# The last batch's two layer norms and its output, in quarters of two tiles on three engines

**Profile.** One profiled execution on the slowest core, in us unless ns is written; L12 is line 12 of the kernel. 1 busy time (PEld: TensorE's weight loads), 2 busy tenths in 40 slices (PEclk: granted clock), 3 DMA queues, 4 the chain that ended last, 5 costly groups with the idle time before them and its releaser, 6 DMA issues.

```text
span 832.6 us, 18217 instructions
## 1 busy us (share of the span) xinstructions
PE 739.2 (89%) x7196; PEld 344.7 (41%) x7200; DVE 304.7 (37%) x694; ACT 630.1 (76%) x811; POOL 137.9 (17%) x146
## 2 busy tenths in 40 slices
PE   3888499999999999999999999999978997999870
PEld 2444133333333333333333333333754755657360
DVE  6698611011011101100110110111865678676674
ACT  3777389999999999999999999997045453573411
POOL 6344230000000000000000000001110244442333
PEclk9999779999999999999999999999979999999995
DMA  5549584266347336514632651500000000001011
GB/s 154 170 152 202 178 153 62 27 91 82 62 49 89 51 39 77 71 29 53 77 44 33 77 68 25 60 0 0 1 0 1 2 0 26 26 1 50 2 50 51
DMA packets 43918, 49.61 MB, mean 60 GB/s; under 512 B 9334, under 2 KB 31295, under 8 KB 43879
## 3 DMA queue, kind: packets, MB, share of 16 engines
q1 hardware_dynamic: 42470, 48.55, 34.2%
q10 hardware_dynamic: 1408, 0.57, 0.3%
HBM read 31.93 MB, written 17.17 MB: 59 GB/s over the span
## 4 chain that ended last, share of the span: by engine, by line
PE 61%; DVE 14%; ACT 10%; issue 9%; DMA 2%; SPq 1%; POOL 1%; another core or an unknown queue 1%; ACTq 0%; POOLq 0%; DVEq 0%
PE psum L1336 23%; PE psum L1320 21%; ACT region L662 7%; PE psum L1453 5%; PE psum L1244 3%; PE psum L1426 2%; DVE region L1049 2%; PE psum L1376 2%; DMA qk_parts<-comb 2%; PE psum L1399 1%; DVE ln_v_stats L795 1%; PE psum L1256 1%; DVE vall L1084 1%; DVE ln_t_stats L795 1%; PE psum L1390 1%
## 5 line engine op out<-in xcount | busy, mean ns | idle before, releaser
L662 ACT ACTIVATE region<-psum 128x1024 f32<-128x1024 f32 x512 | 469.8, 1142 | 8.8 <-PE psum L1320 8.6
L1320 PE MATMUL psum<-region 99*32 99x512 bf16 x4096 | 270.6, 381 | 6.3 <-issue 5.6
L1336 PE MATMUL psum<-region 128*32 128x512 f32 x2048 | 270.4, 600 | 3.1 <-ACT region L662 0.8
L1320 PEld LDWEIGHTS psum<-region 99*32 99x32 bf16 x4096 | 117.3, 96 | 218.8 <-issue 152.2
L959 DVE STREAM_TRANSPOSE region<-psum 128x512 f32<-128x512 f32 x32 | 22.9, 717 | 424.0 <-PE psum L1336 424.0
L1336 PEld LDWEIGHTS psum<-region 128*32 128x32 f32 x2048 | 53.8, 109 | 88.8 <-ACT region L662 55.1
L502 POOL COPY region<-vall 128x512 f32 (+1 forms) x16 | 11.8, 741 | 402.2 <-PE psum L1336 402.2
L1453 PE MATMUL psum<-w,vall 128*128 128x256 f32 x320 | 70.9, 380 | 0.0
L1426 PE MATMUL psum<-region,w 128*128 128x512 f32 x128 | 62.7, 613 | 5.3 <-DVE vall L1084 5.3
L1453 PEld LDWEIGHTS psum<-w,vall 128*128 128x128 f32 x320 | 60.6, 190 | 10.6 <-issue 2.4
L743 ACT ACTIVATE region<-region,shift_v,ln_v_rstd 128x256 f32<-128x256 f32 x32 | 16.6, 590 | 56.1 <-DVE shift_v L1133 56.1
(11 more groups left out here) (145 smaller groups left out, 597.6 us busy)
## 6 DMA issues: line engine op xcount, KB each, us to landing
region<-qk_parts SPq DMA_DIRECT2D x192, 128.0 KB
qk_parts<-comb SPq DMA_DIRECT2D x48, 256.0 KB, 3.2
xall<-in_L_attn_x SPq DMA_DIRECT2D x8, 512.0 KB, 3.5
out<-region SPq DMA_DIRECT2D x8, 512.0 KB, 2.9
w<-in_L_ffn_W SPq DMA_DIRECT2D x1, 512.0 KB
w<-in_L_ffn_W SPq DMA_DIRECT2D x2, 256.0 KB
shift_parts<-zeros SPq DMA_DIRECT2D x1, 384.0 KB, 2.3
region<-shift_parts SPq DMA_DIRECT2D x14, 24.0 KB
```

The lines of the kernel that those rows point to most:

```text
L662: act.activation(probs[:, s % PROBS, :], bank(2 * SLOT[s], 2), ACT.Exp, scale=SCALE).then_inc(exp_done, 1)
L1320: ins = pe.matmul(bank(2 * SLOT[s] + c)[strip:strip + 32, :], krows[g][0:ROWS, j, kt * P + strip:kt * P + strip + 32], qrows[g][0:ROWS, j, ...
L1336: ins = pe.matmul(bank(6 + c)[j * 32:(j + 1) * 32, :], vst[g][:, kt, j, :], probs[:, (m * JH + j) % PROBS, c * CHUNK:(c + 1) * CHUNK], sta ...
```

**Timings so far.**

| what | value |
|---|---|
| time, median of 3 runs | 834.37 us (833.22 to 836.68) |
| profiled execution: time, span in the trace | 834.3 us, 832.6 us |
| busy: TensorE, ScalarE, VectorE, GpSimd | 739.2, 630.1, 304.7, 137.9 us |
| end of the last product (line 1453) | 807.03 us |
| end of GpSimd's last addition (line 525) | 829.07 us |
| store of a half, 512 KB: median from issue to landing | 2.9 us |
| VectorE, multiplication by gamma over four tiles (line 1121) | 1.22 us |
| VectorE, addition of a product to `f`, two tiles (line 1095) | 0.69 us |

**Reference program.**

```python
def block(x):                      # x: 4 x 1024 x 256, float32
    x = x + layernorm(attention(layernorm(x)))     # 16 heads of 16
    x = x + layernorm(ffn(layernorm(x)))
    return x

def ffn(f):                        # gamma, beta: one value per column
    m = mix(f)                     # three neighbouring tokens, weights per column
    h = einsum('bsd,pdm->bspm', m, W1) + b1        # nine paths
    paths = einsum('bspm,pmd->bspd', h, W2) + b2
    scores = tanh(m @ Wo1 + bo1) @ Wo2 + bo2
    chosen = paths of argmax(scores)               # one path per token
    return layernorm(f + chosen) * gamma + beta
```

**Modification.** The last batch's norms and output go in four quarters of two tiles. For quarters 0 to 2 the first norm goes over ScalarE (`quarter_norm`), VectorE (gamma) and GpSimd (beta; for quarter 2 VectorE adds beta), and the second over ScalarE (`quarter_result`) and GpSimd (`quarter_residual`). Quarter 3 stays on VectorE but for the roots, the last addition of `x` included. SyncE stores four quarters in place of two halves. `QT` is 2, `QUARTERS` is 4, and `last_quarter` is a new semaphore. Batches 0 to 2 are unchanged.

```diff
@@ -402,13 +411,19 @@
                         between[k]()
 
-            with sp.Fori(0, B) as b:
+            with sp.Fori(0, B - 1) as b:
                 for h in range(HALVES):
                     sp.wait_ge(res_ready, HALVES * b + h + 1)
                     sp.dma_start(out_d[bass.ds(b, 1), :, h * HT:(h + 1) * HT, :].rearrange("b p t e -> (b p) t e"),
                                  res[:, h * HT:(h + 1) * HT, :]).then_inc(stored[h], 16)
+            for q in range(QUARTERS):
+                if q < QUARTERS - 1:
+                    sp.wait_ge(res_ready, by_quarter(q))
+                else:
+                    sp.wait_ge(last_quarter, 1)
+                sp.dma_start(out_d[B - 1, :, quarter(q), :], res[:, quarter(q), :]).then_inc(stored[q // 2], 16)
             for h in range(HALVES):
-                sp.wait_ge(stored[h], 16 * (B + 1))
+                sp.wait_ge(stored[h], 16 * (B + 2))
 
         @block.gpsimd
@@ -559,24 +574,48 @@
                     inverse_root(ln_y, b + 2, every)
                 if not first:
                     residual(b - 1, 1)
-                half_root(ln_t, b, 0)
                 if not last:
+                    half_root(ln_t, b, 0)
                     layer_shift(b, 0)
                 if ahead:
                     attention_residual(b + 2)
                     inverse_root(ln_r, b + 2, every)
-                if last:
-                    half_root(ln_v, b, 0)
-                    residual(b, 0)
+
+            def quarter_shift(q):
+                inverse_root(ln_t, HALVES * (B - 1) + q, quarter(q))
+                pool.wait_ge(ln_t.rstd_ready, by_quarter(q))
+                pool.tensor_tensor(shift_t[:, quarter(q)], ln_t.mean[:, quarter(q)], ln_t.rstd[:, quarter(q)],
+                                   ALU.mult).then_inc(shift_t_ready, 1)
+
+            def quarter_beta(q):
+                pool.wait_ge(gamma_done, by_quarter(q))
+                part_ = tsb[:, quarter(q), :]
+                pool.tensor_tensor(part_, part_, bet[:, :, :].broadcast_to([P, QT, E]), ALU.add).then_inc(beta_done, 1)
+
+            def quarter_residual(q):
+                pool.wait_ge(w_ready, by_quarter(q))
+                part_ = res[:, quarter(q), :]
+                at = TILES * (B - 1) + q * QT
+                pool.tensor_tensor(part_, part_, xall[:, at:at + QT, :], ALU.add).then_inc(res_ready, 1)
 
             for b in range(2):
                 inverse_root(ln_y, b, every)
                 inverse_root(ln_r, b, every)
             for b in range(B):
                 sequence(b, b == 0, b == B - 1, b < B - 2)
-            half_root(ln_t, B - 1, 1)
-            half_root(ln_v, B - 1, 1)
-            residual(B - 1, 1)
+            quarter_shift(0)
+            quarter_shift(1)
+            quarter_beta(0)
+            quarter_shift(2)
+            quarter_beta(1)
+            inverse_root(ln_v, HALVES * (B - 1), quarter(0))
+            inverse_root(ln_t, HALVES * (B - 1) + 3, quarter(3))
+            inverse_root(ln_v, HALVES * (B - 1) + 1, quarter(1))
+            quarter_residual(0)
+            inverse_root(ln_v, HALVES * (B - 1) + 2, quarter(2))
+            inverse_root(ln_v, HALVES * (B - 1) + 3, quarter(3))
+            quarter_residual(1)
+            quarter_residual(2)
 
         @block.scalar
...
@@ -765,8 +804,6 @@
                     if ahead:
                         scale_attended(b + 2)
                     layer_norm(b, 0)
-                else:
-                    last_norm(b, 0)
 
             for h in range(HALVES):
                 act.sem_inc(stored[h], 16)
@@ -779,12 +816,32 @@
             hidden(0, True)
             for b in range(B):
                 sequence(b, b == 0, b == B - 1, b < B - 2)
-            last_norm(B - 1, 1)
+
+            def quarter_norm(q):
+                act.wait_ge(shift_t_ready, by_quarter(q))
+                for t in range(q * QT, (q + 1) * QT):
+                    ins = act.activation(tsb[:, t, :], tsb[:, t, :], ACT.Identity, bias=shift_t[:, t:t + 1],
+                                         scale=ln_t.rstd[:, t:t + 1])
+                ins.then_inc(normed, 1)
+
+            def quarter_result(q):
+                act.wait_ge(stored[q // 2], 16 * B)
+                act.wait_ge(shift_v_ready, by_quarter(q))
+                for t in range(q * QT, (q + 1) * QT):
+                    ins = act.activation(res[:, t, :], tsb[:, t, :], ACT.Identity, bias=shift_v[:, t:t + 1],
+                                         scale=ln_v.rstd[:, t:t + 1])
+                ins.then_inc(w_ready, 1)
+
+            for q in range(3):
+                quarter_norm(q)
+            for q in range(3):
+                quarter_result(q)
 
         @block.vector
         def _(dve):
-            def statistics(ln, call, n, source, dynamic=False, sign=1.0):
+            def statistics(ln, call, n, source, dynamic=False, sign=1.0, taken=None):
+
                 later = not isinstance(call, int) or call > 0
                 if later:
...
@@ -800,12 +857,14 @@
                 dve.tensor_tensor(ln.m2[:, n], ln.stats[:, n, 2], ln.stats[:, n, 5], ALU.add).then_inc(ln.step, 1)
                 if later:
                     dve.wait_ge(ln.var_ready, call)
+                if taken is None:
+                    taken = call
                 dve.wait_ge(ln.step, LEVELS * call + 2)
                 dve.tensor_scalar(ln.mean[:, n], ln.sum[:, n], sign * 0.5, None, ALU.mult)
                 dve.tensor_tensor(ln.sq[:, n], ln.dif[:, n], ln.dif[:, n], ALU.mult)
                 dve.tensor_scalar(ln.var1[:, n], ln.m2[:, n], 1.0 / E, EPS, ALU.mult, ALU.add).then_inc(ln.step, 1)
                 if later:
-                    dve.wait_ge(ln.rstd_ready, call)
+                    dve.wait_ge(ln.rstd_ready, taken)
                 dve.wait_ge(ln.step, LEVELS * call + 3)
                 dve.scalar_tensor_tensor(ln.var[:, n], ln.sq[:, n], 0.25, ln.var1[:, n], ALU.mult,
                                          ALU.add).then_inc(ln.var_ready, 1)
@@ -1098,22 +1157,7 @@
             def last_stats(b, h):
                 dve.wait_ge(ffn_read, 4 * b + 2 * h + 2)
                 statistics(ln_t, HALVES * b + h, slice(h * HT, (h + 1) * HT), lambda t: tsb[:, t, :],
-                           sign=1.0 if b == B - 1 else -1.0)
-
-            def scaled(b, h):
-
-                dve.wait_ge(ln_t.rstd_ready, HALVES * b + h + 1)
-                for t in range(h * HT, (h + 1) * HT):
-                    ins = dve.scalar_tensor_tensor(tsb[:, t, :], tsb[:, t, :], ln_t.mean[:, t:t + 1], gam[:, 0, :],
-                                                   ALU.subtract, ALU.mult)
-                link(ins)
-
-            def shifted(b, h):
-
-                for t in range(h * HT, (h + 1) * HT):
-                    ins = dve.scalar_tensor_tensor(tsb[:, t, :], tsb[:, t, :], ln_t.rstd[:, t:t + 1], bet[:, 0, :],
-                                                   ALU.mult, ALU.add)
-                link(ins)
+                           sign=-1.0)
 
             def by_gamma(b, h):
                 dve.wait_ge(normed, HALVES * b + h + 1)
@@ -1121,8 +1165,7 @@
                 dve.tensor_tensor(part_, part_, gam[:, :, :].broadcast_to([P, HT, E]), ALU.mult).then_inc(gamma_done, 1)
 
             def scaled_stats(b, h):
-                if b < B - 1:
-                    dve.wait_ge(beta_done, HALVES * b + h + 1)
+                dve.wait_ge(beta_done, HALVES * b + h + 1)
                 statistics(ln_v, HALVES * b + h, slice(h * HT, (h + 1) * HT), lambda t: tsb[:, t, :])
 
             def last_shift(b, h):
@@ -1133,6 +1176,68 @@
                 dve.tensor_tensor(shift_v[:, n], shift_v[:, n],
                                   shift_y[:, bass.ds(b, 1), n].rearrange("p b t -> p (b t)"),
                                   ALU.add).then_inc(shift_v_ready, 1)
+
+            def quarter_stats(ln, q, sign=1.0):
+                statistics(ln, HALVES * (B - 1) + q, quarter(q), lambda t: tsb[:, t, :], sign=sign,
+                           taken=HALVES * (B - 1))
+
+            def added(q):
+                second_residual(B - 1, q, False)
+                dve.wait_ge(ffn_read, 4 * (B - 1) + q + 1)
+                quarter_stats(ln_t, q, 1.0 if q == QUARTERS - 1 else -1.0)
+
+            def quarter_gamma(q):
+                dve.wait_ge(normed, by_quarter(q))
+                part_ = tsb[:, quarter(q), :]
+                dve.tensor_tensor(part_, part_, gam[:, :, :].broadcast_to([P, QT, E]), ALU.mult).then_inc(gamma_done, 1)
+
+            def quarter_shift(q):
+                n = quarter(q)
+                dve.wait_ge(ln_v.rstd_ready, by_quarter(q))
+                link(dve.scalar_tensor_tensor(shift_v[:, n], ln_v.mean[:, n], -1.0, ln_v.rstd[:, n], ALU.mult, ALU.mult))
+                dve.tensor_tensor(shift_v[:, n], shift_v[:, n], shift_y[:, B - 1, n], ALU.add).then_inc(shift_v_ready, 1)
+
+            def ends_in_quarters(b):
+
+                added(0)
+                added(1)
```

(60 more changed lines are left out.)

**Estimate beforehand.** The bound was the tail behind the last products, almost alone on VectorE: start 803.4, work 17.2 to 820.6, hold to 821.6, additions to 825.0, then 0.7 and store 3.0 gave span 828.7; forecast time 830.3 us, range 828.2 to 833.0.

**Effect.** The kernel needs nearly the same time, 0.44% less.

| | before | after |
|---|---|---|
| time, median of 8 runs | 834.44 us (832.70 to 836.68) | 830.50 us (829.88 to 831.77) |
| ratio, 95% interval | | 0.9956 (0.9943 to 0.9970) |
| profiled execution: time, span | 834.3, 832.6 us | 830.96, 829.2 us |
| end of the last product | 807.03 us | 808.20 us |
| tail: from there to the end of the span | 25.57 us | 21.00 us |

The kernel is 0.44% faster by the ratio of the table; the quotient of the two medians is 0.9953. The forecast was 830.3 us with a range of 828.2 to 833.0, so the time lies inside it.

A forecast was written before the change was run, and what follows sets the result against it.

The forecast's parts named there:

- The sum: Last batch's tail, followed along VectorE's chain through the quarters: span ends at 828.7 us instead of 832.6, less 3.9 us.
- start of VectorE's unbroken chain: GpSimd ends the previous batch's residual at 801.0; root, shift and ScalarE's two tiles put the start at 803.4 us.
- VectorE's work up to the shift of quarter 1: Six statistics at 1.8, residuals, passes and two shifts, without a gap: 17.2 us, to 820.6.
- VectorE held by GpSimd's addition in mid-chain: VectorE waits while GpSimd adds; one quarter's addition of 1.2 us in mid-chain costs about 1 us, giving 821.6.
- from there to the end of the last addition: After 821.6: ScalarE's quarter 1.0 and two GpSimd additions 2.4 give 825.0, then the last quarter's own addition 0.7 us.
- store behind it: Store of half the bytes after the last addition: about 3.0 us, ending the span at 828.7 us.
- VectorE waits while GpSimd adds: VectorE operations beside GpSimd's additions last until those end: a 0.17 us sum had taken 0.45 in the profile before.
- The ending: Last results and additions: ScalarE's quarter 1.0, two GpSimd additions 2.4, then the last quarter's own addition 0.7 us, in sequence.
- Filling the waits: Another quarter's work fills VectorE's waits for the roots, about 1.0 us each, while calls of statistics double.
- The slower case: VectorE and GpSimd block each other at five wide GpSimd operations and short waits pile up: some 6 us, 836.3; slower 0.07.

**Why the prediction was right in its sum, and where its steps were off.**

**What caused the gain.** The tail behind the last product, 25.57 us, became 21.00 us. The two largest causes are the ending in smaller pieces and the first norm shared between three engines. Taken apart in steps, of these 4.57 us: writing the ending (ScalarE's result, GpSimd's addition, the store) in pieces of two tiles gives 1.8 us, shown by that edit alone in the kernel before (1.84) and together with the next one (1.81); dropping 19 bare semaphore increments gives 0.46 us; working in quarters with VectorE still doing all of the first norm gives 0.75 us more; sharing the first norm with ScalarE and GpSimd gives the last 1.55 us, shown by taking the sharing alone out of the changed kernel. The order matters for the sizes: 19 increments put back into the changed kernel cost 1.87 us, where they stood behind the wait for the last addition of a product and left VectorE idle for 1.81 us, against 1.19 in the kernel before.

**The sum.** The prediction forecast 830.3 us, and 830.5 was measured. It held a gain over 0.5% and a change within 0.5% about equally likely; the measured 0.44% (0.30 to 0.57) lies just inside. It went by VectorE's chain through the quarters and put the end of the span 21.7 us behind the last product; it was 21.0. By its terms:

| term | forecast | measured |
|---|---|---|
| start of VectorE's unbroken chain, against the last product | -3.6 us | -3.89 us |
| VectorE's work up to the shift of quarter 1 | 17.2 us | 16.73 us |
| VectorE held by GpSimd's addition in mid-chain | about 1.0 us | 1.01 us |
| from there to the end of the last addition | 4.1 us | 4.35 us |
| store behind it | 3.0 us | 2.8 us |

The start was early because a root of two tiles takes 0.7 us and the prediction took the 1.0 of four tiles. The work was less because a quarter's statistics take 1.69 us, not 1.8: 0.6 us less in six calls, and 0.15 more in the rest. The parts of the error add up to 0.7 us. That the time came within 0.2 us is in part luck: in the profiled execution the last product ended at 808.20 us and not at the 807.0 that the sum started from, which hides the shorter tail.

**VectorE waits while GpSimd adds.** This step held, and the run that cut GpSimd's three additions of `x` to one element shows it: VectorE's three operations beside them fell from 1.89, 1.76 and 1.63 us to 0.88, 0.74 and 0.69. The Trainium skill, "SBUF — State Buffer", section "Who interferes with whom", states that VectorE and GpSimd share a pair of ports under an exclusive lock, and that a VectorE instruction with two SBUF inputs contends with a GpSimd instruction that reads SBUF. This trace agrees for the pass (two inputs from SBUF, 1.89 us) and for the addition (1.63 us). The same section says that an instruction with at most one SBUF input, outside the two-port modes, does not contend: here the statistics of two tiles took 0.75 us at 810.37 while GpSimd added beta from 809.81 to 811.07, and 0.75 without company. VectorE's result for the last quarter has one wide input and was held all the same (0.74 became 1.76 us); no run here shows in which mode it ran.

**The ending.** The prediction had ScalarE's quarter, both additions of GpSimd and then VectorE's last addition follow one another, 4.1 us. That held: GpSimd's second addition ended at 823.32 + 2.53 = 825.85, and VectorE's addition, which alone takes 0.69 us, started at 824.77 and ended at 826.40. The length was 4.35 us. What the prediction did not have is that VectorE's result for the last quarter, just before its addition, was held as well, 1.76 us for 0.74.

**Filling the waits.** The prediction named the filling of the waits for the roots as what the change does, and the fill is real: VectorE's waits for roots, from some 10 us ahead of the end of the last product on, fell from 3.9 to 0.3 us. But eight calls of statistics at 1.69 us stand for four at 2.44, an estimate from these rows of 3.8 us more work for VectorE. Some 1.4 us of it cost nothing, as the first quarter's call ran where VectorE in the kernel before had waited 1.5 us for a product; so by this estimate about 2.4 of the 3.6 us are paid back. VectorE also waited 1.25 us for ScalarE's first quarter, a wait that the kernel before does not have. Quarters without the sharing left 22.55 us of tail, only 0.75 less than the kernel before with the ending in two pieces and no increments.

**A step that was missing.** The prediction did not see the 19 increments, 1.19 us of VectorE's idle time in the kernel before. Its sum went by the chain of the new kernel, and so was not harmed; its account of where the gain comes from was. Taken alone they would have suggested 1.2 us, yet without them the tail fell by 0.46: an operation on four elements of each partition then took 2.20 us, to the end of GpSimd's addition, which is 0.73 us more than the held operation of the kernel before.

**The slower case.** The prediction's way to a slower kernel was that VectorE and GpSimd hold each other up at all five wide GpSimd operations, about 6 us. VectorE was held at GpSimd's three additions of `x`, 2.97 us in all. At the two additions of beta it was in an addition that reads a product from PSUM (0.68 us, as without GpSimd beside it) and in statistics, and lost nothing.

**What stays open.** The split comes from one traced execution of each kernel; only the whole change is a difference in time clear of its interval. The two edits of the kernel before together took 2.27 us off the tail, which would be a ratio of 0.9973, and measured 0.9989 (0.9975 to 1.0004). The runs with the additions of `x` cut and with the first norm on VectorE alone were made on another chip than the other four. Of the 0.75 us of the quarters, the traces show 1.60 us gained up to the shift that releases ScalarE's last results and 0.85 us lost in the ending behind it; no run has that ending alone.

**What to carry to other kernels.**

Before a chain's end is cut into smaller pieces, price the small operations that do not shrink: here they took back, by the estimate above, about two thirds of the waits that were filled, and the plainest edit, the ending in two pieces, gave 1.8 of the 4.6 us. Where GpSimd and VectorE work at once, put beside GpSimd's wide operations those of VectorE that are not held (statistics, additions that read PSUM). Idle time that ends in another engine's operation is not worth its length: 1.19 us of it cost the end 0.46 us where such a wait followed, and 1.81 us cost 1.87 where none did.

**What the runs showed of the hardware that was not expected.**

GpSimd's power of a few columns follows their number: 1.01 us for four columns, 0.70 to 0.71 for two. Beside VectorE operations with two SBUF inputs it took 0.87 to 1.08 us for two, so the hold goes both ways.

An operation on four elements of each partition is held until GpSimd's wide addition ends: with the 19 increments taken out of the kernel before, it took 2.20 us, from 815.43 to 817.63, where it took 0.17 in the kernel before, and the addition ended at 817.61.

A bare semaphore increment costs VectorE about 0.09 us, 19 of them from 810.33 to 812.16 in the kernel before; put back into the changed kernel, their 1.8 us went through to the end.
